# One-hot matrices of two routing stages, divided anew between VectorE and GpSimd

### What is the reference?

```python
# layer 0: route to the best two of 16 experts
topk_w, topk_idx = jax.lax.top_k(scores, TOP_K)
...
# layer 1
hidden_after_attn = hidden_states + proj_out
ln2 = _layernorm(hidden_after_attn, ln2_weight, ln2_bias).reshape(-1, H_)
...
pos = (jnp.cumsum(onehot, axis=0) * onehot).sum(-1) - 1
keep = pos < cap
buf = buf.at[exp_idx, pos_c].add(ln2[tok] * keep[:, None].astype(dtype))
h1 = jax.nn.gelu(jnp.einsum('ech,efh->ecf', buf, moe_w1))
h2 = jnp.einsum('ecf,ehf->ech', h1, moe_w2)
...
return hidden_after_attn + moe_out.reshape(S_, B_, H_)
```

### What does the change do?

Layer 0: the token numbers are multiplied into `rowhot` instead of `tilehot`, in the same instruction as the comparison (a second operation with a per-partition operand, from a new float32 table `token`); VectorE's multiplication of `tilehot` is gone. GpSimd makes the row one-hots of the first 14 tiles, and VectorE those of the last two, after its comparison of tile numbers. Layer 1: VectorE adds the last two groups of `hid` to `x`, each ahead of a step of the router; GpSimd no longer does. Layer 1's one-hots stay as they were.

```diff
+ROWS_DVE = 2
...
+        token = sb("token", [P, NT])
...
+        def row_onehot(eng, wide, t, k):
+
+            return eng.tensor_scalar(rowhot[:, t, k, :], wide[:, :], rrow[:, t, k:k + 1], token[:, t:t + 1], ALU.is_equal, ALU.mult)
...
+            pool.iota(token[:, :], pattern=[[P, NT]], base=0, channel_multiplier=1, allow_small_or_imprecise_dtypes=True)
...
             def row_onehots(b):
 
                 pool.wait_ge(rrow_ready, b + 1)
-                for t in range(TB * b, TB * b + TB):
+                for t in range(TB * b, min(TB * b + TB, NT - ROWS_DVE)):
                     for k in range(2):
-                        last = pool.tensor_scalar(rowhot[:, t, k, :], iota[:, :], rrow[:, t, k:k + 1], None, ALU.is_equal)
+                        last = row_onehot(pool, iota, t, k)
                 last.then_inc(rowhot_ready, 1)
...
-            pool.wait_ge(rtile2_made, 1)
-            for c in range(ROWS_POOL, TB):
-                add_hidden(c)
             pool.wait_ge(slots2_ready, 1)
...
-            last = tile_onehots(NSLOT0, token16)
+            one_hots(tilehot[:, :, :, 0:NSLOT0], NSLOT0, rtile16)
+            for t in range(NT - ROWS_DVE, NT):
+                for k in range(2):
+                    last = row_onehot(dve, iota16, t, k)
             last.then_inc(tilehot_ready, 1)
...
+            def add_hidden(c):
+
+                dve.tensor_tensor(x[:, c:NT:TB, :], x[:, c:NT:TB, :], hid[:, c % 2, :, :], ALU.add).then_inc(x3_done, 1)
...
             routed_stats(c)
+            add_hidden(c - 1)
             router_diff(c - 1)
             choose2(c - 1)
             dve.tensor_scalar(signed16[:, :, 0], token16[:, :, 0], 1.0, None, ALU.add)
             dve.tensor_scalar(signed16[:, :, 1], token16[:, :, 1], -1.0, -1.0, ALU.mult, ALU.add)
+            add_hidden(TB - 1)
             router_diff(TB - 1)
```

### Where does the old version spend its time?

One profiled execution on the slowest core, in us unless ns is written; L12 is line 12 of the kernel. 1 busy time (PEld: TensorE's weight loads), 2 busy tenths in 40 slices (PEclk: granted clock), 3 DMA queues, 4 the chain that ended last, 5 costly groups with the idle time before them and its releaser, 6 DMA issues.

```text
span 934.3 us, 13333 instructions
## 1 busy us (share of the span) xinstructions
PE 784.2 (84%) x4290; PEld 560.2 (60%) x4290; DVE 662.5 (71%) x1773; ACT 468.6 (50%) x894; POOL 291.3 (31%) x308
## 2 busy tenths in 40 slices
PE   2999998999899999689975798899975619999990
PEld 2854784387449644477853465576744518888870
DVE  5689579867886678855537565658689686777766
ACT  3578566656656772223332426463532407777750
POOL 3010010021002001365526770434332063766730
PEclk9999999999999999999997999899987558999995
DMA  7101002000000000759957210000000512645618
GB/s 246 46 8 39 1 1 68 1 1 1 24 1 1 24 1 0 293 181 291 305 115 244 83 35 1 0 24 1 24 0 1 200 53 62 247 172 201 222 55 277
DMA packets 47795, 82.90 MB, mean 89 GB/s; under 512 B 5648, under 2 KB 36368, under 8 KB 47472
## 3 DMA queue, kind: packets, MB, share of 16 engines
q1 hardware_dynamic: 39664, 60.15, 18.9%
q0 software_dynamic: 7632, 20.85, 7.6%
q10 hardware_dynamic: 432, 1.05, 0.3%
HBM read 60.14 MB, written 21.89 MB: 88 GB/s over the span
## 4 chain that ended last, share of the span: by engine, by line
PE 53%; DVE 16%; issue 12%; ACT 9%; POOL 6%; DMA 4%; SPq 0%; DVEq 0%; POOLq 0%; ACTq 0%
PE acc_psum L645 9%; PE ring_psum L633 7%; PE ring_psum L880 3%; PE ring_psum L818 2%; PE ring_psum L1028 2%; PE ring_psum L899 2%; PE ring_psum L830 2%; PE acc_psum L818 2%; PE ring_psum L1050 2%; DVE prod L2251 2%; PE ring_psum L602 2%; PE ring_psum L575 2%; ACT h_parts L1702 2%; POOL rowhot L1208 1%; ACT h L1700 1%
## 5 line engine op out<-in xcount | busy, mean ns | idle before, releaser
L1411 ACT ACTIVATE probs<-ring_psum,mbias,rkey 128x512 f32<-128x512 f32 x128 | 89.8, 777 | 38.8 <-issue 21.4
L1857 DVE TENSOR_TENSOR psums<-psums,probs 128x1024 f32<-128x1024 f32 x72 | 88.1, 1224 | 15.6 <-ACT probs L1411 9.6
L645 PE MATMUL acc_psum<-probs,vals 128*64 128x512 f32 x384 | 96.3, 606 | 2.9 <-ACT probs L1411 2.9
L1208 POOL TENSOR_SCALAR rowhot<-iota,rrow 128x128 f16<-128x128 f32 x32 | 22.6, 724 | 193.8 <-DVE rtile L1949 193.8
L1297 POOL DMA_INDIRECT y_choices<-y,y_to x40 | 42.6, 1064 | 47.3 <-DVE y L2447 38.2
L1228 POOL DMA_INDIRECT xg<-h_rows,source x47 | 44.6, 950 | 34.4 <-PE ring_psum L810 30.1
L645 PEld LDWEIGHTS acc_psum<-probs,vals 128*64 128x64 f32 x384 | 23.9, 136 | 50.2 <-issue 41.7
L880 PE MATMUL ring_psum<-ctx_t,uT 128*128 128x512 f32 x100 | 49.9, 639 | 2.8 <-ACT uT L1489 1.6
L1284 POOL DMA_INDIRECT xg<-l_rows,source x40 | 46.7, 1167 | 16.5 <-issue 9.4
L1028 PE MATMUL ring_psum<-eT_parts,w_parts 128*128 128x320 f32 x288 | 47.1, 317 | 3.7 <-issue 2.3
L1028 PEld LDWEIGHTS ring_psum<-eT_parts,w_parts 128*128 128x128 f32 x288 | 43.4, 192 | 7.7 <-issue 5.9
(11 more groups left out here) (421 smaller groups left out, 2076.9 us busy)
## 6 DMA issues: line engine op xcount, KB each, us to landing
w<-in_w SPq DMA_DIRECT2D x32, 512.0 KB, 7.0
y_rows<-ysb SPq DMA_DIRECT2D x47, 128.0 KB, 4.4
ctx_in<-in_ctx SPq DMA_DIRECT2D x8, 512.0 KB, 3.8
e_gu<-in_e_gu SPq DMA_DIRECT2D x1, 4096.0 KB, 14.2
ctx_t<-in_ctxT SPq DMA_DIRECT2D x8, 512.0 KB, 5.7
ctx_n<-in_ctx SPq DMA_DIRECT2D x8, 512.0 KB, 5.5
y_choices<-zeros SPq DMA_DIRECT2D x1, 4096.0 KB, 16.0
y_both<-y_choices SPq DMA_DIRECT2D x16, 256.0 KB, 6.0
```

The source lines that it names most:

```text
L645: last = pe.matmul(acc_psum[h * DH0:(h + 1) * DH0, m % 2, :], vals[:, j, (2 * p + h) * DH0:(2 * p + h + 1) * DH0], probs[:, n % NPROB, h, ...
L1411: act.activation(probs[:, n % NPROB, h, :], ring.bank(key), ACT.Exp, bias=lbias[:, :] if j < TB else mbias[:, b, j - TB:j - TB + 1], scale ...
L1857: dve.tensor_tensor(dst, dst, src, ALU.add).then_inc(psums_added, 1)
```

### How fast was the old version?

| | |
|---|---|
| median of 3 runs | 929.79 us (928.85 to 937.19) |
| profiled execution's own time | 936.08 us |
| span in the profile | 934.3 us |
| granted clock of TensorE, mean | 0.93 |
| PE busy | 784.2 us (84%) |
| DVE busy | 662.5 us (71%) |
| ACT busy | 468.6 us (50%) |
| POOL busy | 291.3 us (31%) |
| chain that ended last: PE, DVE, issue, ACT, POOL, DMA | 53%, 16%, 12%, 9%, 6%, 4% |
| POOL rowhot L1208 in that chain | 1% |

### What did the forecast say?

Where the change acts, TensorE stands still and the order list of the tokens is the path. Savings of 1.75 us in layer 0 and 4.05 us in layer 1 sum to 5.8 us, giving 924.0 us, range 920.5 to 928.5.

### Faster or slower?

Run time stayed within half a per cent, down by 0.49%.

| | before | after |
|---|---|---|
| median, executions in turn | 933.78 us (15 runs, 928.85 to 938.31) | 929.38 us (15 runs, 923.61 to 933.73) |
| ratio | | 0.9951, 95% interval 0.9928 to 0.9974 |
| profiled execution's own time | 936.08 us | 928.97 us |
| span of the profile | 934.3 us | 927.2 us |
| DVE busy | 662.5 us | 657.9 us |

The kernel became 0.49% faster: 4.6 us (2.4 to 6.7) of 933.78 us. The forecast saving of 5.8 us lies in that interval, but 929.38 us lies above the range of 920.5 to 928.5 us.

A forecast was written before the change was run, and what follows sets the result against it.

The forecast's parts named there:

- The forecast saving of 5.8 us: Both layers' order lists of tokens: ready 1.75 us and 4.05 us earlier, with the gathers and experts behind them moving along.
- The saving forecast for layer 1: Layer 1's tile comparison and product: about 1.8 us each instead of 3.90 and 3.78, so the list comes 4.05 us earlier.
- VectorE's additions: Layer 1, before the list: some 1.2 us each, in router waits of 2.51 and 3.86 us, so they cost nothing.
- The cause: Layer 1's slow tile passes: put down to GpSimd's long additions, since a like comparison in layer 0 took 1.73 us.
- The saving forecast for layer 0: Layer 0's order list of tokens: copied at about 395.65 instead of 397.40, 1.75 us gained.
- GpSimd's one-hots: Layer 0's last batch: four from 387.2 at 0.58 us each, done near 392 even at twice that.
- VectorE's row one-hots: Layer 0, after the tile comparison ends at 392.8: four of 128 numbers, estimated at 0.15 to 0.2 us each.
- The longer batches of GpSimd in the attention of layer 0: GpSimd's earlier one-hot batches in layer 0: their second operation lies in idle time.
- the level from which the forecast starts: Whole kernel before the change: 929.79 us, the time from which the forecast saving is taken.
- The way to a slower kernel that the forecast named: Layer 1 passes stay at 3.8 us, VectorE's row one-hots take 0.6 us or more: layer 0's list 0.5 us later, about 931 us.

### Why the forecast saving held in layer 1 and the forecast time did not

- **The main cause: GpSimd's two late additions of attention rows stood in the way of VectorE's one-hots in layer 1.** VectorE's two tile passes of 1536 numbers took 3.90 and 3.78 us beside GpSimd's additions of 1024 numbers, and 1.75 and 1.76 us without them. With the additions moved to VectorE and nothing else changed the kernel took 930.47 us against 933.67 us (ratio 0.9971, 0.9954 to 0.9989). With them left on GpSimd, and only started as soon as their rows were ready, it took 930.47 us as well (0.9962, 0.9943 to 0.9981). So the removal of the overlap is what pays, and it makes up most of the whole change's 4.6 us (ratio 0.9951, 0.9928 to 0.9974).
- **The saving forecast for layer 1, 4.05 us from additions that no longer overlap the tile passes, held in the trace, and the times allow it.** From the last place to the first gather the trace shows 15.23 us before and 11.07 us after, 4.16 us less. In the time the two runs just named gained 2.7 us (1.0 to 4.3) and 3.5 us (1.8 to 5.3). VectorE's additions were forecast at 1.2 us each in gaps of its wait for the router, at no cost; they take 1.22 us, and 0.81 us of the shorter gap is left. The cause had been inferred from one comparison only (1.73 us in layer 0 for a like pass), and in that one GpSimd was at work too, on one-hots of 128 numbers. How the engines collide was not said, and the runs show it: in turns by whole instruction. With each addition split in four, the passes took 2.28 and 2.16 us. The Trainium skill's page "SBUF — State Buffer", section "Who interferes with whom", has this as its rule: a VectorE instruction with two SBUF inputs contends with a GpSimd instruction that reads SBUF, and the second to issue is blocked until the first is done. The traces agree: the first addition took 6.58 us, the 4.43 us of VectorE's pass and 2.15 us of its own.
- **The saving forecast for layer 0, 1.75 us from row one-hots shared with VectorE and a product left out, held in the trace and is not shown in the time.** The list is copied 8.62 us behind the last place, after 10.46 us before: 1.84 us less. Two inputs of the forecast were mis-sized without effect. GpSimd's one-hots were taken at 0.58 us each; with the second operation they take 0.79 us, and four end at 391.3, ahead of VectorE's. VectorE's row one-hots were put at 0.15 to 0.2 us; they take 0.31 us, but overlap, and four take 0.98 us. The forecast also left out why GpSimd had needed 8.64 us for eight one-hots. Eight in attention took 4.67 us, and here the last two alone took 4.62 us, beside VectorE's passes. At the pace in attention GpSimd would have been done at 391.9 (an estimate: 387.21 + 4.67), ahead of VectorE, whose second pass ended at 394.6. So it was a collision that made the list wait here too, as far as the trace shows; no run tests it alone. Layer 0's part alone measured 934.48 us against 933.67 us (1.0005, 0.9985 to 1.0024), where 0.998 was due. Making that list 4.76 us and 9.48 us later made the kernel 5.9 us (4.0 to 7.8) and 10.7 us (7.8 to 13.6) slower, so the stretch is on the path. Why less than 1.84 us arrived with layer 0's part alone, 1.4 us at most by its interval, stays open.
- **The longer batches of GpSimd in the attention of layer 0 were forecast to cost nothing, and the trace bears it out.** A batch of eight takes 6.23 us in place of 4.67 us, and VectorE's normalization beside it still takes 3.35 and 0.69 us.
- **The step that failed is the level from which the forecast starts, 929.79 us for the kernel before.** That was the median of three executions between 928.85 and 937.19 us, and over 15 executions the kernel before had a median of 933.78 us. Of the 5.4 us between the forecast 924.0 us and the measured 929.38 us this is 4.0 us; the rest is a saving smaller than 5.8 us by an amount that the interval of 2.4 to 6.7 us allows. From 933.78 us, 5.8 us less is 928.0 us, which the range held. A range of 8 us around a level known to some 8 us was too narrow: in the 15 executions of the kernel after alone the time ran from 923.61 us at a mean granted clock of 0.938 to 933.73 us at 0.929.
- **The way to a slower kernel that the forecast named did not come about, and its price was added wrongly.** It had the layer 1 passes stay slow and VectorE's row one-hots take 0.6 us or more each, with layer 0's list some 0.5 us later and a time of about 931 us. With VectorE free for them at 392.8, four of 0.6 us and the 2.2 us of its work behind them, the list comes at 397.4, as before; and 0.5 us on top of 929.79 us is 930.3 us.

### What carries over to other kernels?

Where a VectorE pass takes twice its known time, look for a GpSimd instruction that begins inside the pass before it, and move GpSimd's work to where VectorE waits or reads PSUM: here the earlier start alone gave as much as the change of engine did. If the work must stay in that place, short instructions make VectorE wait less than long ones (some 0.5 us instead of 2.15 us), though here no gain in the kernel's time was clear of the noise (0.9992, 0.9972 to 1.0012). And when a change is worth half a per cent, forecast the ratio, and take the level and its spread from more than three executions.

### What did the runs show of the hardware?

- VectorE's passes that read two SBUF tensors and GpSimd's additions took turns by whole instructions in layer 1 while both had work: 4.43 us of VectorE, 2.15 us of GpSimd, 1.75 us of VectorE, and so on. An addition of 2.36 us on GpSimd alone shows as 6.58 us in the trace, wait included, so such a duration is not the cost of the instruction.
- With GpSimd's short one-hots of layer 0 only one side was held up: two of them took 4.62 us beside VectorE's passes, where the median of one is 0.60 us, and VectorE's first pass took 1.73 us, no longer than with GpSimd idle.
- VectorE's additions with one operand in PSUM ran beside a GpSimd addition undisturbed, 0.67 us each.
- A second operation with a per-partition operand makes GpSimd's 128-number comparison longer, from 0.60 to 0.79 us in the median.
- The granted clock from 41 to 125 us, in attention, with TensorE equally busy (82.0 and 82.1 of 84 us), was 1.00 in one execution of the kernel before and 0.92 in one with layer 0's part alone, where 1.00 is the level of 2.4 GHz and the mean of 0.92 has some time at 1.2 GHz in it. The stretch between GpSimd's first two scalings of queries took 79.77 and 84.47 us. That difference alone is as large as the whole effect of the change.
